# Key copy, value blocks, causal biases and bank-by-bank copies put in another order in a six-stage perceiver kernel

### Which function is being tuned?

```python
def reference(x, ctx_768, mask_BxS_bf1, mask_BxS2_bf1, ...):   # x (16, 64, 256), ctx_768 (16, 1601, 192), f32
    # stage A, B: 4 heads of 32, scores over 1601 context keys, top 32 kept, softmax, mean over heads,
    #             FiLM of the layernormed x, an S4D long convolution, FiLM, an MLP of 1024 with GELU
    x = x + _L0_xattn_ref(_layernorm(x, axis=-1), ctx_768, mask_BxS_bf1, mask_BxS2_bf1, ...)
    # stage C: 16 heads of 16, latent keys and values, rotary embedding, softmax over 64 tokens
    x = x + _L0_attn_ref(_layernorm(x, axis=-1), ...)
    # stage D: 8 experts of 128 with top 2, and one shared expert
    x = x + _L0_ffn_ref(_layernorm(x, axis=-1), ...)
    # stage E: 16 heads of 16 over the same 1601 context keys
    x = x + _L1_xattn_ref(_layernorm(x, axis=-1), ctx_768, mask_BxS2_bf1, ...)
    # stage F: 16 heads of 64 with 16 memory keys, heads mixed before and after a causal top-64 softmax
    x = x + _L1_attn_ref(_layernorm(x, axis=-1), ...)
    # stage G: an MLP of 1024 with ReLU, then a layernorm
    x = x + _L1_ffn_ref(_layernorm(x, axis=-1), ...)
    return x

def _L1_xattn_ref(x, context, context_mask, Wq, Wk, Wv, Wo):       # stage E
    q = (x @ Wq).reshape(B, N, HEADS, hd).transpose(0, 2, 1, 3)
    k = (context @ Wk).reshape(B, M, HEADS, hd).transpose(0, 2, 1, 3)
    v = (context @ Wv).reshape(B, M, HEADS, hd).transpose(0, 2, 1, 3)
    scores = jnp.einsum('bhid,bhjd->bhij', q, k) * scale
    scores = jnp.where(context_mask[:, None, None, :], scores, max_neg)
    attn = jax.nn.softmax(scores, axis=-1)
    ...
    return out @ Wo

def _L1_attn_ref(x, Wq, Wk, Wv, pre_proj, post_proj, mem_k, mem_v, Wo, bo):   # stage F
    ...
    dots = jnp.einsum('bhid,bhjd->bhij', q, k) * SCALE
    dots = jnp.einsum('bhij,hk->bkij', dots, pre_proj)
    dots = jnp.where(causal[None, None], NEG, dots)
    top = jax.lax.top_k(dots, SPARSE_TOPK)[0]
    dots = jnp.where(dots < top[..., -1:], NEG, dots)
    attn = jax.nn.softmax(dots, axis=-1)
    attn = jnp.einsum('bhij,hk->bkij', attn, post_proj)
    ...
    return out @ Wo + bo
```

### Which lines change?

Six orders are changed; no arithmetic is added or left out.

1. Stage A: the low product and copy of key step 12 stand between the turns of the power tables 2 and 3 instead of behind both. On ScalarE the exponentials of unit 3 come ahead of key 12, and `rowdiag_out(2)` behind the power tables.
2. End of stage B: one value block stands between key product 15 and its low product, one behind it (before: two behind). The first value blocks use banks 6, 7, 4, 5 in turn, and each bank waits for the last key step in that bank instead of all 16.
3. Stage C: two value blocks fewer on TensorE (before the wait for the latent copy, and before the wait for the attention output), two fewer on ScalarE.
4. Stage E: 3 instead of 2 blocks in the layernorm, one more in front of score piece 4.
5. End of stage E: the four causal biases stand behind the last output product (before: between the products).
6. Stage F: the products of the dots and of the mixed probabilities signal after each bank, and ScalarE waits for each bank instead of both.

```diff
--- before.py
+++ after.py
@@ -515,9 +515,9 @@
 
 
         VALUE_STEPS = [(b, c) for b in range(B) for c in range(NJ)]
-        EARLY, IN_NORM, IN_QUERIES, BEHIND_PIECES = 15, 17, 19, 22
-        BEFORE_PIECE = (7, 10, 13)
-        VALUE_BANK = [4 + n % 4 for n in range(IN_NORM)] + [6 + n % 2 for n in range(len(VALUE_STEPS) - IN_NORM)]
+        EARLY, IN_NORM, IN_QUERIES, BEHIND_PIECES = 13, 16, 18, 22
+        BEFORE_PIECE = (4, 7, 10, 13)
+        VALUE_BANK = [4 + (n + 2) % 4 for n in range(IN_NORM)] + [6 + n % 2 for n in range(len(VALUE_STEPS) - IN_NORM)]
 
         def pe_value(pe, mm, n):
             b, c = VALUE_STEPS[n]
@@ -526,8 +526,9 @@
             if n == 0:
                 pe.wait_ge(S["kfreq"], 2)
                 pe.wait_ge(S["cx_out"], B)
-                pe.wait_ge(S["kv_lo"], len(KEY_STEPS))
                 pe.wait_ge(S["wv1_in"], 16 * 2)
+            if VALUE_BANK[n] not in VALUE_BANK[:n]:
+                pe.wait_ge(S["kv_lo"], len(KEY_BANK) - KEY_BANK[::-1].index(VALUE_BANK[n]))
             if VALUE_BANK[n] in VALUE_BANK[:n]:
                 pe.wait_ge(S["values"], n - VALUE_BANK[:n][::-1].index(VALUE_BANK[n]))
             js = slice(c * EC, c * EC + r)
@@ -752,8 +753,8 @@
             gathered_turn(0)
             pe_key(pe, mm, 12)
             turn_powers(2)
+            pe_key_low(pe, mm, 12)
             turn_powers(3)
-            pe_key_low(pe, mm, 12)
             context_values(0)
             lag_products(0)
             lag_products(1)
@@ -907,12 +908,12 @@
             gather_out(0)
             act_key(act, 11)
             cx_out(0)
+            exps_all(3)
             act_key(act, 12)
-            exps_all(3)
+            powers_turned(2)
+            act_key_low(act, 12)
+            powers_turned(3)
             rowdiag_out(2)
-            powers_turned(2)
-            powers_turned(3)
-            act_key_low(act, 12)
             exps_tops(3)
             rowdiag_out(3)
             for g in range(len(GROUPS)):
@@ -1220,8 +1221,9 @@
                 i_ = mm(o, hid[:, c, :], wB2["w2"][:, c, :], start=False, stop=c == 7)
             i_.then_inc(S["y_psum"], 1)
             pe_key(pe, mm, 15)
+            pe_fill(pe, mm, 1)
             pe_key_low(pe, mm, 15)
-            pe_fill(pe, mm, 2)
+            pe_fill(pe, mm, 1)
 
         def act_B(act):
             act.wait_ge(S["B_ct_psum"], 2)
@@ -1294,7 +1296,6 @@
             both_halves(pe, mm, "C", PS[:, 3, 0:P], [wC["adown"][:, c, :] for c in range(2)], xs
                         ).then_inc(S["C_psum"], 1)
             mm2(PS[:, 2, 0:D], xs, [wC["aq"][:, c, :] for c in range(2)])
-            pe_fill(pe, mm, 1)
             pe.wait_ge(S["C_latT"], 2)
             mm(PS[:, 2, D:2 * D], latT, wC["akv"][:, 0:D], start=True, stop=True).then_inc(S["C_psum"], 1)
             for b in range(2):
@@ -1347,7 +1347,6 @@
             cp(latT, PS[:, 3, 0:P]).then_inc(S["C_latT"], 1)
             cp(lat2, PS[:, 3, 0:P].rearrange("p (b i) -> p b i", b=2).unsqueeze(2).to_broadcast([P, 2, 2, T])
                ).then_inc(S["C_latT"], 1)
-            act_fill(act, 1)
             act.wait_ge(S["C_made"], c_made("vz0"))
             act.wait_ge(S["C_psum"], c_done("v"))
             for h in range(2):
@@ -1364,7 +1363,7 @@
             act_fill(act, 2)
             act.wait_ge(S["C_psum"], c_done("pr_tp"))
             cp(flat(prT), bank(PS[:, 0:2, :], 8 * P)).then_inc(S["C_prT"], 1)
-            act_fill(act, 2)
+            act_fill(act, 1)
             act.wait_ge(S["C_psum"], c_done("oc_tp"))
             cp(flat(ocT), PS[:, 3, 0:D]).then_inc(S["C_ocT"], 1)
             act_fill(act, 1)
@@ -1702,17 +1701,15 @@
 
             pe.wait_ge(S["X_sb"], 2)
             mm(PS[:, 0, 0:D], ident, X[:], start=True, stop=False, skip_group_check=True)
-            pe.wait_ge(S["wF2_in"], 16 * 2)
-            pe.wait_ge(S["E_max"], len(STAGES) * NM)
-            causal_bias(mm, 4)
             sum_rows(s)
-            causal_bias(mm, 5)
             pe.wait_ge(S["wo1_in"], 16 * 8)
             for k in (0, 2, 1):
                 out_product(k)
-            causal_bias(mm, 6)
             out_product(s).then_inc(S["y_psum"], 1)
-            causal_bias(mm, 7)
+            pe.wait_ge(S["wF2_in"], 16 * 2)
+            pe.wait_ge(S["E_max"], len(STAGES) * NM)
+            for bank_ in range(4, 8):
+                causal_bias(mm, bank_)
 
         def causal_bias(mm, bank_):
 
@@ -1866,7 +1863,8 @@
                         pe.wait_ge(S["F_k"], c // 4 + 1)
                     i_ = mm(PS[0:KEYS, 2 * w + c // 4, (c % 4) * P:(c % 4 + 1) * P], fk[:, c, w, :],
                             fqz[:, c, w].rearrange("p i h -> p (i h)"), start=True, stop=True)
-                i_.then_inc(S["F_dT_psum"], 1)
+                    if c % 4 == 3:
+                        i_.then_inc(S["F_dT_psum"], 1)
             for w in range(B):
                 pe.wait_ge(S["F_dT"], w + 1)
                 for i in range(8):
@@ -1892,7 +1890,8 @@
                 for i in range(8):
                     i_ = mm(PS[0:KEYS, 2 * w + i // 4, (i % 4) * P:(i % 4 + 1) * P], fd[w][:, i, :], wF2["mix"][:, 1, :],
                             start=True, stop=True)
-                i_.then_inc(S["F_pT_psum"], 1)
+                    if i % 4 == 3:
+                        i_.then_inc(S["F_pT_psum"], 1)
             for w in range(B):
                 pe.wait_ge(S["F_pT"], w + 1)
                 pe.wait_ge(S["F_v"], w + 1)
@@ -1922,8 +1921,8 @@
                             PS[hs, bk, :].rearrange("p (c t) -> p c t", c=4), AD ** -0.5)
                 i_.then_inc(S["F_qz"], 1)
             for w in range(B):
-                act.wait_ge(S["F_dT_psum"], w + 1)
                 for bk in range(2):
+                    act.wait_ge(S["F_dT_psum"], 2 * w + bk + 1)
                     i_ = cp(fdT[w][0:KEYS, :, 8 * bk:8 * bk + 8].rearrange("p i (c h) -> p c i h", h=2),
                             PS[0:KEYS, 2 * w + bk, :].rearrange("p (c i h) -> p c i h", c=4, h=2))
                 i_.then_inc(S["F_dT"], 1)
@@ -1940,8 +1939,8 @@
             for w in range(B):
                 cp(fv[0:T, w, :], bank(PS[w * T:(w + 1) * T, 4:6, :], 1024)).then_inc(S["F_v"], 1)
             for w in range(B):
-                act.wait_ge(S["F_pT_psum"], w + 1)
                 for bk in range(2):
+                    act.wait_ge(S["F_pT_psum"], 2 * w + bk + 1)
                     i_ = cp(fdT[w].rearrange("p a b -> p (a b)")[0:KEYS, :].rearrange(
                                 "p (h i) -> p i h", h=H16)[:, 32 * bk:32 * bk + 32, :],
                             PS[0:KEYS, 2 * w + bk, :].rearrange("p (i h) -> p i h", h=H16))
```

### What did one profiled run look like?

One profiled execution on the slowest core, in us unless ns is written; L12 is line 12 of the kernel. 1 busy time (PEld: TensorE's weight loads), 2 busy tenths in 40 slices (PEclk: granted clock), 3 DMA queues, 4 the chain that ended last, 5 costly groups with the idle time before them and its releaser, 6 DMA issues.

```text
span 293.2 us, 6402 instructions; the slowest of 8 cores (287.0 to 293.2 us)
## 1 busy us (share of the span) xinstructions
PE 264.7 (90%) x2695; PEld 193.6 (66%) x2695; DVE 173.6 (59%) x359; ACT 129.9 (44%) x259; POOL 72.0 (25%) x118
## 2 busy tenths in 40 slices
PE   8799999998699999899899899889999889967884
PEld 7344556485698667588689775556666749825773
DVE  4949999999980141346256348986795131285122
ACT  5347388587302134433421124565556603265230
POOL 5739999999000000100000310200000000000000
PEclk9779899999689999999999999999999999899999
DMA  6999300007430099689990198200000007000000
GB/s 149 259 327 291 130 0 1 0 2 199 169 121 22 2 223 199 109 302 288 191 195 11 44 325 300 41 4 2 4 6 2 4 0 289 2 0 0 2 0 18
DMA packets 12098, 31.04 MB, mean 106 GB/s; under 512 B 3714, under 2 KB 8068, under 8 KB 10917
## 3 DMA queue, kind: packets, MB, share of 16 engines
q1 hardware_dynamic: 11780, 30.50, 37.6%
q10 hardware_dynamic: 290, 0.14, 0.2%
HBM read 25.38 MB, written 0.13 MB: 87 GB/s over the span
## 4 chain that ended last, share of the span: by engine, by line
PE 69%; DVE 12%; ACT 9%; issue 6%; DMA 3%; POOL 1%; SPq 1%; POOLq 0%; DVEq 0%; ACTq 0%
PE PS L636 5%; DVE keys_region L1805 5%; PE PS L641 5%; PE PS L1595 4%; PE PS L1643 4%; PE PS L487 4%; ACT keys_region L356 3%; PE PS L488 3%; PE PS L2146 3%; PE PS L663 3%; PE PS L2147 3%; PE PS L1622 3%; PE PS L534 3%; DMA z_region<-in_ctxT 3%; ACT z_region L356 3%
## 5 line engine op out<-in xcount | busy, mean ns | idle before, releaser
L422 POOL TENSOR_TENSOR bn<-bn,mhalf 128x1 f32<-128x1 f32 x10 | 5.5, 552 | 156.4 <-DVE bn L372 156.4
L356 ACT ACTIVATE z_region<-PS 128x128 f32<-128x128 f32 (+10 forms) x44 | 23.8, 583 | 40.3 <-PE PS L663 9.4
L1805 DVE TENSOR_REDUCE keys_region<-PS 128x1 f32<-128x401 f32 (+1 forms) x64 | 34.0, 570 | 7.0 <-PE PS L1595 6.5
L1754 ACT ACTIVATE keys_region<-PS 124x1024 f32<-124x1024 f32 (+1 forms) x28 | 26.4, 963 | 17.6 <-PE PS L1622 17.3
L356 ACT ACTIVATE keys_region<-PS 128x400 bf16<-128x400 f32 (+8 forms) x48 | 21.5, 485 | 22.1 <-PE PS L488 14.7
L1000 DVE MATCH_REPLACE8 z_region<-z_region 128x1601 f32<-128x1601 f32 x16 | 29.0, 1810 | 0.0
L1595 PE MATMUL PS<-z_region,keys_region 97*64 97x400 bf16 (+1 forms) x128 | 20.1, 347 | 2.3 <-DVE keys_region L1805 1.2
L356 ACT ACTIVATE values_region<-PS 124x256 f32<-124x256 f32 (+1 forms) x26 | 9.7, 383 | 25.1 <-PE PS L535 25.0
L994 DVE MAX8 z_region<-z_region 128x8 f32<-128x1601 f32 x11 | 20.0, 1822 | 0.3 <-PE PS L663 0.2
L371 DVE BATCH_NORM_STATS2 bn<-PS 128x6 f32<-128x256 f32 x6 | 2.6, 432 | 28.2 <-PE PS L1220 7.8
L636 PE MATMUL PS<-z_region 128*128 128x512 f32 (+1 forms) x32 | 16.3, 595 | 2.0 <-DMA z_region<-in_ctxT 2.0
(11 more groups left out here) (380 smaller groups left out, 541.4 us busy)
## 6 DMA issues: line engine op xcount, KB each, us to landing
z_region<-keys_region SPq DMA_DIRECT2D x24, 200.1 KB
w_region<-in_wD SPq DMA_DIRECT2D x1, 4008.0 KB, 18.8
w_region<-in_wF SPq DMA_DIRECT2D x1, 3072.0 KB, 12.8
z_region<-in_ctx SPq DMA_DIRECT2D x2, 1152.0 KB
w_region<-in_wB SPq DMA_DIRECT2D x2, 1024.0 KB, 6.0
values_region<-in_wG SPq DMA_DIRECT2D x1, 2048.0 KB, 9.8
w_region<-in_wB SPq DMA_DIRECT2D x1, 1792.0 KB
z_region<-in_wC SPq DMA_DIRECT2D x1, 1412.0 KB, 6.7
```

What stands on the lines that cost most here:

```text
L356: return nc.scalar.activation(o, i, ACT.Copy, scale=scale)
L1754: nc.scalar.activation(eP[g % RING][0:r, 0:n, :], PS[0:r, 2 * (g % 2):2 * (g % 2) + n, :], ACT.Exp).then_inc(S["E_p"], 1)
L1805: v.tensor_reduce(emx[s % 2][:, n // len(PIECES), n % len(PIECES):n % len(PIECES) + 1], PS[:, piece_bank(s, n), 0:js[1] - js[0]], AXX, ALU ...
```

### How long did it take before?

| | before |
|---|---|
| executions | 295.89, 298.8, 330.96 us |
| profiled execution | 295.21 us, span of the slowest core 293.2 us |
| TensorE matmul busy | 264.7 us (90%), 2695 instructions |
| VectorE, ScalarE, GpSimd busy | 173.6, 129.9, 72.0 us (59%, 44%, 25%) |
| chain that ended last | TensorE 69%, VectorE 12%, ScalarE 9%, issue 6%, DMA 3%, GpSimd 1% |
| spans of the eight cores | 287.0 to 293.2 us, mean granted TensorE clock 0.967 to 0.994 |

### Faster or slower?

The kernel now needs 3.5% less time.

The changed kernel took 286.28 us (median of 6 executions, 285.3 to 289.77), the kernel before beside it 297.11 us: ratio 0.9651, 95% interval 0.9576 to 0.9726, about 10.4 us faster. The median lies 0.2 us under the stated range; 0.9651 of the 298.8 us known beforehand is 288.4 us. The profiled execution took 288.65 us, against 295.21 us of the one before.

The account below looks back on a forecast made before the run. TensorE was taken to bound the kernel; 2.0 + 1.9 - 0.9 + 1.8 + 0.9 + 0.4 = 6.1 us off the profiled 295.2 gave 289.1, plus 0.9 us for lost gains: 290.0 us, range 286.5 to 294.5.

Parts of the forecast that it names:

- Bound by TensorE: Whole kernel where the change acts: TensorE carries 69% of the chain that ended last; gains come only from filled idle time or side work moved.
- Stage A, 2.0 us for the wait: Stage A: TensorE's 2.89 us idle until key 12's low copy shrinks, gaining 2.0 us, with products up to the mean following gaplessly.
- End of B and stage C, 1.9 us for value blocks: Value blocks moved into the key wait (0.9 us), from before the latent product (0.6) and before the attention output (0.4).
- Stage E, minus 0.9 us: Stage E: the value block before score piece 4 holds up starved VectorE, costing 0.9 us.
- The other block: Stage E: the value block added in the layernorm fits into an idle microsecond, so no cost was counted.
- Causal biases off the path, 1.8 us: End of stage E: three biases of about 0.8 us, partly overlapped, leave the path and run under the layernorm: 1.8 us gained.
- Stage F, 0.9 us for copying the mixed probabilities bank by bank: Stage F: a bank is ready 0.93 us ahead of its pair, so the four copies start that much earlier: 0.9 us gained.
- 0.4 us for the dots: Stage F: the dots, signalled and awaited bank by bank, give 0.4 us.
- lost gains: Whole kernel: 0.9 us added back to the forecast time for gains that end in another wait.
- the strongest way to the other side: 2% lower TensorE clock costs 5.3 us, VectorE's top-k eats stage A's gain: 297.5 us, no gain; within 2% had chance 0.36.

### Why was the prediction right in direction and on the path, and where it was off?

**The main cause.** The change shortens the path by 5 to 6 us, and the cores ran at a higher granted TensorE clock, which makes up the rest of the 10.4 us (0.9651 on 297.1 us). Path, by the cleanest cores: 1.1 us (key copy in stage A: 20.46 us from layernorm to layernorm with the wait in place and full clock, 19.34 without it), 2.4 us (value blocks in B and C, 23.81 to 21.39), minus 0.9 us (block in front of score piece 4, 12.40 to 13.26), 2.2 us (causal biases behind the output products, 74.0 to 71.8), 0.7 us (stage F, 37.96 to 37.23): 5.5 us. The recorded clocks give nearly the same: an estimate from a straight line of core span against granted clock through the compared executions, read at 0.98, is 288.8 and 289.1 us for the kernel before in two series and 284.0 us for the changed kernel, so about 5 us at one clock. With the biases alone moved it is 286.8 us, with dummy products in the layernorm gap and nothing moved 289.0 us.

The clock is the rest. The changed kernel had a mean granted clock of 0.987; the kernel before had 0.960 in one series and 0.977 in another, and in the series of the comparison itself its clocks were not recorded. In the series at 0.960 the changed kernel with the old stage A order and dummy products in its wait had 0.985, and a core's mean span was 292.2 us before and 283.1 us with it: 9.1 us, of which 4.6 at one clock. Moving the biases alone made the kernel 5.4 us faster (0.9817) with 1.9 us of path, and raised the mean clock from 0.977 to 0.987; dummy products in the layernorm gap at the end of stage E, with no useful work moved, made it 1.4 us faster (0.9952) and raised it to 0.982. How the clock's share divides among the gaps isn't settled.

**Bound by TensorE.** Right for the kernel before: its share of the chain was 69%, and filling or removing its waits is what paid. In stage A it stopped being so after the change, as the next item shows.

**Stage A, 2.0 us for the wait, with all products behind it following without a gap.** Mis-sized. The wait for the key copy had been 2.03 to 3.02 us on the eight cores and became 0.56 us at most, but only 1.1 us of it reaches the next layernorm: the last mean products now wait for VectorE's top-k (0.20 us on the slowest core). What the prediction left out is the rows behind the wait: 32 lag products took 5.86 us, and 3.84 us in the changed kernel. With the wait kept and filled with dummy products they took 3.84 us as well, on 16 of 16 cores of two kernels, against 15 of 56 in the seven kernels with the wait unfilled. From layernorm to layernorm that gave 1.7 us against the profile of the kernel before, and 1.1 us against the average of those seven. With the full change and the old stage A order the kernel took 289.69 us (0.974), with the dummies in the wait 287.95 us (0.9694). Only part of the clock's gain lasts: 5 of 8 cores of the changed kernel have a stretch at the lower level (1.2 GHz, granted 0.5) that starts at 89.5 to 93.0 us, in stage B, so that the time at that level between 60 and 100 us fell only from 5.5 to 3.4 us a core in the mean of the profiled executions.

**End of B and stage C, 1.9 us for value blocks taken out of TensorE's way.** Right in kind and somewhat small: 2.4 us measured on the cleanest core and 2.1 in the mean. The mean is smaller since three of eight cores wait for the stacked keys' transfer (up to 1.7 us).

**Stage E, minus 0.9 us for the block in front of score piece 4.** Right: 0.86 us. The other block, added in the layernorm, cost nothing that the segments show.

**Causal biases off the path, 1.8 us.** Right on the path: 2.2 us ahead of the statistics, less 0.3 us because the biases run on 0.5 us past the diagonal matrix. Not foreseen is what it does to the clock. In profiles of kernels with the biases in the old place and an idle gap of 1.06 us ahead of the stage F turn, 4 of 8 cores went to a granted clock of 0.81 in stage F in three kernels and stayed there up to 47 us (in one of them two more had been there since 170 us), and for 6.4 us in the kernel before; with the biases in the gap, or dummies in it, 0 of 44. Left out of the 44 are four cores of the kernel with biases and bank-by-bank copies moved, which had gone to 0.81 at 149 or 168 us, long before the gap. The clock fell 6 to 8 us behind the layernorm (up to 11 us in the kernel before), in the middle of an unbroken row of products at full clock, and the four cores of the kernel before had also been at 0.81 for 9 us at 22 to 26 us, far from this gap. So the gap goes together with the fall, but why is not shown. The level agrees with the Trainium skill ("TensorE: Matmul & The Clock Gate", "Seeing it yourself"), which tells of a third state of 13/16 (0.812) as a peak-current limit of a whole die; here it came on cores 0 to 3 in one execution and on 0, 1, 4 and 5 in another, so not always by dies. With the value blocks alone six cores of the usual span also had none, which no run explains.

**Stage F, 0.9 us for copying the mixed probabilities bank by bank and 0.4 us for the dots.** The first is right, 0.85 us (copies 0.88 us earlier); the second is twice what came, 0.2 us. With these copies alone changed stage F took 1.04 us less on the cleanest core. The measured path of 5.5 us lies near the sum of 6.1 us partly because these errors cancel: stage A 0.9 us too much, B and C 0.5 us too little.

**The step that failed** is the clock. The prediction added 0.9 us for lost gains and named less idle time, and so a lower clock, as the strongest way to the other side (5.3 us). So it forecast 5.2 us off the profiled time, and 10.4 us came. (Its 297.5 us for the other side adds up to 297.3.) The clock went the other way: 0 of 40 records of a core's clock in the changed kernel lie under 0.962, of the kernel before 40 of 56 in one series and 8 of 72 in another. The short waits of TensorE cost time twice: in stage A 1.1 us for the wait and 1.1 to 1.7 us for the slower products behind it.

### What carries over to other kernels?

Read the products behind each wait of TensorE against the same shape elsewhere: where they are slower, the wait costs more than its idle time. Before rebuilding an order, put dummy products into a free bank in that wait; that prices the clock apart from the wait in one run. Then compare kernels at one granted clock (span against clock, core by core), since the clock of the same kernel differed by 0.017 between two series here. Work that nobody awaits belongs behind the signal to the layernorm, not in front of it, and may run some tenths past it (0.5 us too long cost 0.3 us here).

### What was not expected of the hardware?

- With idle waits of 2.0 to 3.0 us TensorE's granted clock was 0.5 for 3.4 or 6.8 us around the wait's end on 8 of 8 cores of the kernel before; with the same wait filled on 0 of 16. In six other kernels with that wait one to four of eight cores escaped, so it is not certain on each core.
- The stretch at half clock came back 19 to 20 us behind the place of that wait, in stage B, on most cores that had escaped it there, with no idle time of TensorE above 0.4 us in the 16 us ahead of it.
- A granted clock of 0.81 began between 239.5 and 241.7 us, 6 to 8 us behind the layernorm ahead of stage F, and lasted up to 47 us; in the one profile with dummy products in that layernorm's gap of 1.06 us (their row lasts 1.50 us) no core had it there.
- In the changed kernel 6 of 8 cores have a stretch of 3.4 us at half clock that starts at 180 to 185 us, where score pieces and turned scores alternate in stage E; in the kernel before none. It takes back about 1 us of the mean of E0 to F0, the segment between the layernorms of stages E and F (73.93 against 72.91 cleanest). It came in all four kernels with the value blocks in their new places (1, 3, 4 and 6 cores) and on no core of usual span in the others, so they seem to bring it on; which of their moves does was not tried.
- Four of its eight cores also have a stretch of 3.4 us at half clock that starts at 251 to 257 us, in stage F, and take 37.9 to 38.0 us for that stage instead of 37.23, which costs them the whole gain there (37.96 before). No run separates its cause.
